# Second down product into banks of the up products, and five moves in the program order of an attention and FFN kernel

**Profiler page.** How to read it: one execution, slowest core, us unless ns; L and a number is a source line. 1 busy time by engine, 2 the same in 40 slices (tenths; PEclk the granted TensorE clock), 3 DMA queues, 4 the chain that set the end, 5 groups by cost and what they waited for, 6 DMA issues and landing times. The chain is left out here.

```text
span 791.1 us, 13921 instructions
## 1 busy us (share of the span) xinstructions
PE 755.3 (95%) x5508; PEld 478.7 (61%) x5508; DVE 581.4 (73%) x674; ACT 391.2 (49%) x498; POOL 432.9 (55%) x281
## 2 busy tenths in 40 slices
PE   5998999999999999999999999999999999999985
PEld 5875566565656565656565665565556555458875
DVE  6885656765779677957775779677857789998655
ACT  4443355555555455555555555555555455632550
POOL 1253068446944694469446943784387546553532
PEclk9999999999999999999999999999999999999997
DMA  9886760035103530263035103520443312331001
GB/s 240 269 277 235 155 121 15 2 93 96 55 1 70 107 81 1 67 109 108 2 100 109 48 2 79 98 81 1 86 84 97 111 42 76 133 101 34 1 1 54
DMA packets 98169, 68.15 MB, mean 86 GB/s; under 512 B 66806, under 2 KB 76600, under 8 KB 97848
## 3 DMA queue, kind: packets, MB, share of 16 engines
q1 hardware_dynamic: 98104, 67.25, 34.1%
HBM read 41.23 MB, written 17.04 MB: 74 GB/s over the span
## 5 line engine op out<-in xcount | busy, mean ns | idle before, releaser
L1026 POOL TENSOR_TENSOR acc<-acc,em 128x1024 f32<-128x1024 f32 x96 | 235.2, 2450 | 52.5 <-ACT em L1083 49.8
L1167 DVE TENSOR_REDUCE m2p<-xb 128x2 f32<-128x1024 f32 x128 | 156.1, 1222 | 66.6 <-PE xb L1332 66.6
L1175 DVE TENSOR_REDUCE m<-xb 128x2 f32<-128x1024 f32 x128 | 155.7, 1218 | 56.3 <-PE xb L1332 56.3
L1074 ACT ACTIVATE ep<-xb 128x1024 f32<-128x1024 f32 x128 | 131.3, 1026 | 112.0 <-PE xb L1332 111.9
L1083 ACT ACTIVATE em<-xb 128x1024 f32<-128x1024 f32 x128 | 131.1, 1024 | 93.4 <-PE xb L1332 89.1
L1368 PE MATMUL pvm<-em,cpair 128*32 128x512 f32 x1024 | 136.0, 603 | 0.0
L989 POOL TENSOR_TENSOR rot<-rot,sin 128x512 f32<-128x512 f32 x32 | 41.3, 1290 | 120.8 <-DMA rot<-raw 120.7
L1332 PEld LDWEIGHTS xb<-pq,pk 49*128 49x128 f32 x256 | 23.8, 183 | 106.4 <-issue 94.6
L1026 POOL TENSOR_TENSOR acc<-em 128x1024 f32<-128x1024 f32 x16 | 38.2, 2388 | 77.1 <-PE xb L1481 68.9
L1379 PE MATMUL pvp<-ep,vp 128*32 128x512 f32 x512 | 66.6, 592 | 0.0
L1332 PE MATMUL xb<-pq,pk 49*128 49x512 f32 x256 | 64.1, 498 | 0.0
(11 more groups left out here) (283 smaller groups left out, 1341.5 us busy)
## 6 DMA issues: line engine op xcount, KB each, us to landing
rot<-raw SPq DMA_DIRECT2D x128, 64.0 KB, 2.2
pk<-spqk_d SPq DMA_DIRECT2D x48, 128.0 KB, 4.2
sums<-rec_d SPq DMA_DIRECT2D x32, 128.0 KB, 2.9
ctx_d<-ctxr SPq DMA_DIRECT2D x14, 256.0 KB, 2.1
pq<-spqk_d SPq DMA_DIRECT2D x48, 64.0 KB, 2.3
wraw<-wst_d SPq DMA_DIRECT2D x7, 384.0 KB, 5.3
em<-in_o_w SPq DMA_DIRECT2D x1, 2048.0 KB, 7.8
vp<-vp_d SPq DMA_DIRECT2D x8, 256.0 KB, 4.8
```

The costliest lines, as they stand in the source:

```text
L1026: pool.tensor_tensor(acc[:, :, :], before, em[:, j:j + 2, :], ALU.add).then_inc(added, 1)
L1074: act.activation(ep[:, j:j + 2, :], src[:, :, :], ACT.Exp, scale=PAT_SCALE).then_inc(ep_ready, 1)
L1167: dve.tensor_reduce(m2p[:, 2 * tp:2 * tp + 2, t, kt], src[:, :, :], AX, ALU.max).then_inc(x_dve, 1)
L1175: dve.tensor_reduce(m2[:, q, :, t, kt], src[:, :, :], AX, ALU.max).then_inc(x_dve, 1)
```

**Starting point.**

| what | value |
|---|---|
| median of three runs | 795.0 us |
| the profiled execution | 792.92 us, span 791.1 us |
| TensorE matmuls busy | 755.3 us (95%) |
| VectorE busy | 581.4 us (73%) |
| GpSimd busy | 432.9 us (55%) |
| ScalarE busy | 391.2 us (49%) |

**Computes.**

```python
x = x + layernorm(attn(layernorm(x)))          # "first norm" of the epilogue
x = x + layernorm(ffn(layernorm(x)))           # "final norm"

# attn: main heads and pattern heads
scores = einsum("bhqd,bhkd->bhqk", qf, kf) * scale
main_out = (softmax(scores) @ v) @ o_w.T
pattern_out = (softmax(pq @ pk.T * PD ** -0.5) @ pv) @ sp_o_w.T
gates = softmax(x @ gate_w.T + gate_b)
out = gates[..., 0:1] * main_out + gates[..., 1:2] * pattern_out

# ffn, weights dequantized from blocks of 32
h = gelu(x @ up + up_bias)                     # (1024, 1024)
y = h @ down + down_bias                       # (1024, 256)
```

**Change tried.** The second down product goes into two banks that held up products of its own block, and waits for their gelu alone. The final norm of the first block is taken out from between the gelu parts and put behind all of them, on VectorE and on GpSimd. In the ninth slot a pattern division, a main reciprocal and a main division come one to three steps earlier in VectorE's program. The pattern maxima are spread over other steps, and the one of step 2 comes behind the main scores. In the first slot one pattern weight product goes ahead of the first main maximum. In the prologue the gates are computed one job later, and ScalarE's copy of the first weights waits for fewer evacuations.

```diff
--- before.py
+++ after.py
@@ -332,7 +332,8 @@
                     act.wait_ge(logits, 1)
                     act.activation(gl[:, :, :], gl[:, :, :], ACT.Exp).then_inc(gexp, 1)
                 if job == ("lat1", 0):
-                    evacuated(act, n)
+                    evacuated(act, index[("lat0", 0)])
+                    act.wait_ge(ev_act, sum(by_act[:n + 1]))
                     act.activation(wst[:, 0, 0:6, :].rearrange("p c j -> p (c j)"),
                                    wall[0][:, 0, :, :].rearrange("p c j -> p (c j)"), ACT.Copy).then_inc(w0_hi, 1)
 
@@ -405,6 +406,7 @@
                     normalise(0)
                 if job == ("lat0", 0):
                     normalise(1)
+                if job == ("lat0", 1):
                     dve.wait_ge(gexp, 1)
                     link(dve.tensor_reduce(gsum[:, :], gl[:, :, :], AX, ALU.add))
                     link(dve.reciprocal(gsum[:, :], gsum[:, :]))
@@ -433,7 +435,7 @@
 ORDER = [0, 2, 3, 1]
 UNIT_STEP = {0: 0, 2: 1, 3: 3, 1: 5}
 UNIT_FIRST = {0: 0, 2: 1, 3: 4, 1: 7}
-PM_STEP = [0, 0, 1, 2, 1, 2, 1, 2, 1, 2, 1, 2, 1, 0, 0, 0]
+PM_STEP = [0, 0, 1, 1, 1, 1, 2, 2, 1, 2, 1, 2, 2, 0, 0, 0]
 MM_LATE = 9
 QSTEPS = 18
 
@@ -457,7 +459,7 @@
     [("pm", 7), ("sk", 3), ("pm", 8)],
     [("oT", 0), ("pm", 9), ("oT", 1)],
     [("P", 1), ("pm", 10), ("oT", 2)],
-    [("mm", 0), ("sk", 4), ("mm", 1)],
+    [("sk", 4), ("mm", 0), ("mm", 1)],
     [("pm", 11), ("oT", 3), ("sv", 3)],
     [("mm", 2), ("oT", 4), ("pm", 12)],
     [("mm", 3), ("oT", 5), ("pm", 13)],
@@ -484,12 +486,13 @@
         step = []
         if v <= NP:
             step.append(("T", s))
+        ahead = min(PM_STEP[s], 1) if s > 2 else 0
         if v < NP:
-            step += [("pm", pm + i) for i in range(min(PM_STEP[s], 1))]
+            step += [("pm", pm + i) for i in range(ahead)]
         if v <= NP:
             step.append(("M", s))
         if v < NP:
-            step += [("pm", pm + i) for i in range(1, PM_STEP[s])]
+            step += [("pm", pm + i) for i in range(ahead, PM_STEP[s])]
             pm += PM_STEP[s]
         late = [MM_LATE + s] if v < NP else [MM_LATE + 2 * s, MM_LATE + 2 * s + 1]
         if v <= NP:
@@ -1211,12 +1214,12 @@
                         pattern_reciprocal(v - 2)
                     if s == 5:
                         main_division(2 * (v - 2) + 1)
-                    if s == 12:
+                    if s == (9 if v == NP else 12):
                         pattern_division(v - 2)
                 if 1 <= v <= NP:
-                    if s == 12:
+                    if s == (10 if v == NP else 12):
                         main_reciprocal(2 * (v - 1))
-                    if s == (13 if v == NP else 15):
+                    if s == (12 if v == NP else 15):
                         main_division(2 * (v - 1))
 
             links = [0]
@@ -1564,7 +1567,7 @@
 
             n = index[job]
             if job[:2] == ("down", 1):
-                n -= 2
+                n += 2
             if job[0] == "up" and job[1] and job[2] >= 6:
                 n += 2
             return bank[n % 8]
@@ -1693,12 +1696,9 @@
             root(14)
             root(15)
             lo_of_gelu(0, 7)
-            for m in (1, 3):
+            for m in (1, 3, 5, 7):
                 lo_of_gelu(1, m)
-            root(16)
-            for m in (5, 7):
-                lo_of_gelu(1, m)
-            for n in range(17, 19):
+            for n in range(16, 19):
                 root(n)
 
         def tensor_program(pe):
@@ -1771,7 +1771,8 @@
                     mm.then_inc(job_done, 1)
                 elif kind == "down" and job[2] == 0:
                     if job[1]:
-                        pe.wait_ge(ev_down, 2)
+                        pe.wait_ge(gelu_out, 12)
+                        pe.wait_ge(h_hi[0], 10)
                         down_opened(1)
                     down_closed(job[1])
 
@@ -1931,18 +1932,9 @@
             second_norm(7)
             split_gelu(0, 6)
             lo_of_input(1)
-            for m in range(2):
+            for m in range(8):
                 split_gelu(1, m)
-            for m in (2, 3):
-                split_gelu(1, m)
-            final_norm(0, 0)
-            for m in (4, 5):
-                split_gelu(1, m)
-            final_norm(0, 1)
-            for m in (6, 7):
-                split_gelu(1, m)
-            final_norm(0, 2)
-            for i, stage in ((1, 0), (2, 0), (1, 1), (1, 2), (2, 1), (2, 2)):
+            for i, stage in ((0, 0), (0, 1), (0, 2), (1, 0), (2, 0), (1, 1), (1, 2), (2, 1), (2, 2)):
                 final_norm(i, stage)
 
     return sync_program, pool_program, tensor_program, scalar_program, vector_program
```

**Outcome.** Run time stayed within half a per cent, down by 0.44%.

The changed kernel takes 790.29 us in the median of 20 runs (785.72 to 792.85), the kernel before 793.17 us in the median of its 20 runs beside them (790.85 to 796.97). The ratio is 0.9956 with a 95% interval of 0.9941 to 0.9970: by this ratio faster by 3.5 us (the two medians are 2.9 us apart), where 9.5 us were forecast. The profiled execution took 788.47 us.

The account below looks back on a forecast made before the run. TensorE, busy 95% of the span, was taken to bound nearly the whole kernel, with VectorE the limit at the end. Gains of 5 + 2 + 1 + 1 + 0.5 = 9.5 us off 795.0 gave 785.5 us, range 781.5 to 790.0.

Parts of the forecast that it names:

- The end: Second down product: its 4.12 us wait and slow matmuls behind it go, VectorE's norm becomes the limit; 5 us gain.
- The prologue: ScalarE's copy loses a 4.51 us wait for an unneeded VectorE job, gates step aside; 1 to 1.5 us, counted as 1.
- The ninth slot: Earlier divisions remove the 2.0 us in which the output projection waits for the pattern tile; counted as 2 us gain.
- The weight product ahead of the first maximum: First slot: pattern weights' product put ahead covers most of a 1.6 us wait; counted as 1 us gain.
- The pattern maxima: Other steps for the maxima in every slot, where named waits are tenths of a microsecond; 0 to 2 us, counted as 0.5.
- The forecast's way to a slower kernel: Regrouped maxima hold TensorE on VectorE over 2 us in each of seven full slots, about 800 us; slower by over 1%: 0.02.

**Why the forecast had the right sign and less than half of the amount.**

The forecast was 785.5 us, a gain of 9.5 us on 795.0. The change gained 3.5 us (ratio 0.9956, 0.9941 to 0.9970), and the kernel takes 790.29 us. The main cause of the gain is the second down product's new banks: put alone on the kernel before, with the norm moved behind the gelu parts, they give a ratio of 0.9938 (0.9915 to 0.9962), and the way from the last up product (the start of its last matmul) to the end of the span falls from 22.7 to 17.5 us, as it does in every profile that has them. The main cause of the missing gain is the ninth slot's earlier divisions, which were to gain 2 us and cost time: alone on the kernel before they give 1.0024 (1.0001 to 1.0047), 1.9 us more.

**The end: 5 us forecast, 5.2 us found.** The forecast took away the 4.12 us for which TensorE stood before the second down product and the slow matmuls behind that standstill, and then let VectorE's norm set the end. So it is. From the last up product to TensorE's end it takes 8.9 us instead of 15.6. VectorE's statistics of the second block begin at 778.70, 4.4 us earlier than before, although the last up product is 0.75 us later. One count was off, without harm to the sum, as VectorE sets the end: the forecast put about 28 of the 64 matmuls at the lower clock, and the timeline has 22, from 774.09 to 778.74. The adding of the first block takes 1.43 us, not 2.51. In the three profiles with the old end a subtraction of GpSimd runs beside it, and it takes 2.50 or 2.51 us; in the five with the new end none does, and it takes 1.43. The Trainium skill (GPSIMD Engine Reference, section Specifications) says that GpSimd shares its SBUF interfaces with VectorE and names instructions with two SBUF inputs as contending; the lengths of this addition, which has two such inputs, agree with that.

**The prologue: 1 to 1.5 us forecast, 1 in the sum, 1.7 us found.** ScalarE's copy waits 0.56 us instead of 4.51, and the attention's first product comes 1.7 us earlier after the last latent products. With these two edits alone the kernel measured 0.9975 (0.9956 to 0.9994).

**The ninth slot: 2 us gain forecast, a loss found. This is the step that failed.** The forecast said that the earlier divisions remove the 2.0 us for which the output projection waits for the pattern tile. They do; the projection takes the tokens in eight tiles of 128, and in the changed kernel the first tile waits for nothing. But the forecast took TensorE for the limit here, from its 95% over the whole span. In this stage it is VectorE. It comes to its last main division only behind the rest of the quantizing and the first norms, and the fifth projection tile needs that division. From the last main scores' exponential to the end of the division VectorE is busy 23.17 us in either kernel, of 25.88 us before and 25.45 us after the change; TensorE is busy 22.19 us of the latter. In seven of eight profiled variants of the kernel the fifth tile starts 25.6 to 26.2 us after that exponential, whether the first tile waited or not; the eighth is the one in which the last divisions are moved earlier still.

So what TensorE gained at the first tile it stood out at the fifth, 3.36 us in one piece. During this standstill the granted clock fell to 1.2 GHz, until 730.3 us, and the fifth tile took 7.39 us instead of 4.39. That is the loss. The clock of the kernel before had been low as well, from 707.1 to 710.5 us, but ahead of the fifth tile, where it cost hardly anything: the fifth tile came 25.98 us after the exponential, against 25.87 and 25.88 in two variants with the old order whose clock didn't fall there. The three profiles with the moves as the change has them wait 3.36 to 3.38 us at the fifth tile, which then takes 6.08 to 7.39 us; the four with the old order wait 0 to 1.99 us, and it takes 4.39.

With the three divisions put back in the changed kernel, the waits are 2.21 us at the first tile and 1.44 us at the fifth, and the last up product comes 2.7 us earlier after the exponential. With the last divisions moved earlier still, the fifth tile starts 3.0 us earlier, but the transposes behind it wait 2.4 us for VectorE's norms, the clock falls there too, and only 1.7 us are won. The times of these two kernels (ratios 0.9928 and 0.9927) are lower than the changed kernel's, but they prove little: a third kernel measured beside them, which keeps the moves and has the pattern maxima in their old steps, has 0.9928 as well. What shows the step to be wrong are the stages and the moves alone on the kernel before. That VectorE would have to do less here for the stage to shrink is a conclusion that no run has tried.

**The weight product ahead of the first maximum: 1 us forecast, hardly anything found.** The forecast wanted it to cover a 1.6 us wait for VectorE. The product itself needs a bank that the same VectorE instruction empties, and waits 1.54 us for it. From the attention's first product to the first main exponential it takes 56.0 us with the prologue's edits alone on the kernel before and 55.8 us in the changed kernel, neither of which shows the lower clock in that stretch. This is one profile of each, and they differ in the maxima's steps as well.

**The pattern maxima: 0.5 us forecast, no gain found, perhaps a loss.** With the old steps put back in the changed kernel the way from the first main exponential to the last took 604.5 us against 605.2. Of the five kernels with the old steps four take 602.6 to 604.7 us, and the fifth 606.9 with a stretch at the lower clock in it; the three with the new steps take 605.0 to 605.9. TensorE's waits there changed from ScalarE's exponentials mostly to VectorE's maxima, some 7 to 8 us of them either way. The forecast's way to a slower kernel, over 2 us more in each slot, didn't come.

The reference point was off as well: the forecast set out from 795.0 us, a median of three runs, and the kernel before has 793.17 us over 20 runs. The measured ratios of the new end (0.9938), the prologue (0.9975) and the ninth slot (1.0024) multiply to 0.9937, against 0.9956 for the whole. Each has an interval of some 0.002 to either side, so the sum isn't in conflict. Whether the rest of the change costs another 1.5 us (0.0019 of 793) stays open. The maxima's new steps are the likeliest place: the slots of the kernels that have them are 1.5 us longer in the mean, if the one with the lower clock is left aside.

**What to carry to other kernels.**

The bounding engine is read from the stage, not from the span: an engine at 95% over the whole kernel can be the waiting one in a single stage. Before an early wait is removed, the next tile that hangs on the same slow engine has to be looked up, since TensorE will arrive there earlier by all that it gained. And one standstill in one piece can cost more than the same time in two, because of what the clock does in it and behind it: here 3.36 us in one piece were followed by a tile 3.0 us longer, and 2.21 and 1.44 us in two pieces by none.

**What the runs showed of the hardware.**

TensorE's granted clock fell in or behind quite short standstills, and not each time. In the kernel before TensorE waited 1.96 us at the first projection tile, the clock was at its lower level from 707.07 to 710.49, and from the tile's start to the next tile's it took 7.16 us (705.96 to 713.12). With the divisions put back in the changed kernel the same place waited 2.21 us without a fall, and the same way took 5.48 us (704.34 to 709.82). Nor did the clock fall there behind 1.97 us with the prologue's edits alone, or behind 2.40 us with the new end alone. After 3.36 us the fifth tile took 7.39 us in the changed kernel (lower level from 723.44 to 730.27), and 6.08 us after 3.38 us in the kernel with the ninth slot's moves alone (726.93 to 730.35). The spread between runs goes with the clock in part: the changed kernel's fastest run (785.72 us) had a mean granted clock of 0.996, its slowest (792.85 us) 0.986. A difference of 1 or 2 us between two profiles is therefore read by stages, with the clock beside it.

VectorE's pattern division on 128 x 512 took 2.88 us in the kernel before, at 695.31, beside GpSimd additions that ran without a gap from 688.85 to 697.64. Three steps earlier, in the changed kernel, it took 0.68 us, from 681.34 to 682.02, where GpSimd had stood idle until 681.98.
